# Output bias added in the first MoE's loop, attention's two matrices multiplied once, gated additions a step ahead

### What is the reference?

```python
# x: (8, 1024, 256), D = 256; every product in float32
xn = layernorm(x)
x = x + ssm_block(xn) + moe_0(xn)      # ssm_block: scan, layernorm, gelu, @ W_out.T + b_out, + xn
                                       # moe_0: 8 experts, top 2, and a shared expert
xn = layernorm(x)
x = x + attention(xn) + moe_1(xn)      # moe_1: 8 experts with 1024 hidden, top 2, limited capacity

def attention(x):                      # one head; the softmax runs over the axis of heads
    ...
    attention = softmax(attn_logits, axis=1)          # an axis of length 1: every weight is 1
    values = einsum('bhqk,bhkd->bhqd', attention, v)  # so: the sum of v over the sequence
    return einsum('bsf,of->bso', values, w_o)
```

### What does the change do?

The output bias is no longer put into the accumulators by a matmul of 33 rows in each step of the end stage; VectorE adds it to `xr` in the first MoE's loop, in the third eighth of a trip, and the store of `xr` is released after that. The matrices Wv and Wo of attention are multiplied once ahead of the first MoE into `wM`, and the product of `xtot` with Wv in the end stage is gone. On VectorE the gated additions of step n + 1 (`end_experts`) are split in two halves around `shift(n)`, followed by `end_hidden(n + 1)`; `end_attention` is moved between the halves.

```diff
@@ ScalarE
             def end_vrep(b):
-                act.wait_ge(sem("val_ps"), b + 1)
+                act.wait_ge(sem("xtot"), b + 1)
                 ...
-                nc.scalar.activation(vrep[:, :, :], bank[2][:, 0:DK].unsqueeze(2).broadcast_to([P, DK, P]), ACT.Copy).then_inc(sem("vrep"), 1)
+                nc.scalar.activation(vrep[:, :, :], xtot[:, :].unsqueeze(2).broadcast_to([P, DK, P]), ACT.Copy).then_inc(sem("vrep"), 1)
@@ TensorE, ahead of the first MoE
-            for j in range(3):
+            for j in (2, 0):
                 ...
-            pe.wait_ge(sem("wT"), 3)
             pe.wait_ge(sem("y_done"), NG)
+            pe.wait_ge(sem("wT"), 1)
+            for kd in range(DK):
+                for m in range(DK):
+                    last = nc.tensor.matmul(bank[7][:, kd * D:(kd + 1) * D], raws[1][:, m, kd * P:(kd + 1) * P], waT[:, m, :],
+                                            start=(m == 0 and kd == 0), stop=(m == DK - 1), skip_group_check=True)
+            last.then_inc(sem("wT_ps"), 1)
+            pe.wait_ge(sem("wT"), 2)
@@ TensorE, end stage
                 for a in range(4):
-                    if a % 2 == 0:
-                        nc.tensor.matmul(bank[4 + a // 2][:, :].rearrange("p (c d) -> p c d", c=2), one_r[:, :],
-                                         bo_r[:, :].unsqueeze(1).broadcast_to([33, 2, D]), start=True, stop=False, skip_group_check=True)
                     for k in range(DK):
-                        nc.tensor.matmul(out_bank(a), gT4[:, k, a * P:(a + 1) * P], woT[:, k, :], start=False, stop=False, skip_group_check=True)
+                        nc.tensor.matmul(out_bank(a), gT4[:, k, a * P:(a + 1) * P], woT[:, k, :], start=(k == 0 and a % 2 == 0), stop=False, skip_group_check=True)
...
-            def end_val(b):
-                pe.wait_ge(sem("xtot"), b + 1)
-                for m in range(DK):
-                    for k in range(DK):
-                        last = nc.tensor.matmul(bank[2][:, m:m + 1], wvT[:, k, m * P:(m + 1) * P], xtot[:, k:k + 1], start=(k == 0), stop=(k == DK - 1))
-                last.then_inc(sem("val_ps"), 1)
...
-                    last = nc.tensor.matmul(bank[3][:, 0:D], vrep[:, k, :], waT[:, k, :], start=(k == 0), stop=(k == DK - 1))
+                    last = nc.tensor.matmul(bank[3][:, 0:D], vrep[:, k, :], wM[:, k, :], start=(k == 0), stop=(k == DK - 1))
@@ VectorE, first MoE's loop
                 if a == 0:
                     dve.wait_ge(sem("xr_in"), n * 16 + 16)
                     z.run(v.tensor_tensor(xr[:, :, :], xr[:, :, :], xn[:, ds(n * 4, 4), 0:D], ALU.add))
-                    dve.sem_inc(sem("xr_sum"), 1)
                 elif a < 5:
                     z.mark(v.bn_stats(zst[:, a - 1, :], yb[:, ds(n * 4 + (a - 1), 1), :].rearrange("p o d -> p (o d)")))
+                if a == 2:
+                    z.run(v.tensor_tensor(xr[:, :, :], xr[:, :, :], bo[:, :].unsqueeze(1).broadcast_to([P, 4, D]), ALU.add))
+                    dve.sem_inc(sem("xr_sum"), 1)
@@ VectorE, end stage
-            def end_experts(n):
+            def end_experts(n, k):
                 r = n % 2
-                dve.wait_ge(sem(f"xg_in{r}"), n // 2 * 16 + 16)
-                dve.wait_ge(sem(f"yl_in{r}"), n // 2 * 16 + 16)
-                for k in range(2):
-                    for a in range(4):
-                        ...
-                    y.settle()
+                if k == 0:
+                    dve.wait_ge(sem(f"xg_in{r}"), n // 2 * 16 + 16)
+                    dve.wait_ge(sem(f"yl_in{r}"), n // 2 * 16 + 16)
+                for a in range(4):
+                    ...
+                y.settle()
...
+            end_hidden(0)
+            for k in range(2):
+                end_experts(0, k)
             for n in range(2 * NB):
+                more = n + 1 < 2 * NB
                 b = (n - 3) // 2
-                end_hidden(n)
-                end_experts(n)
                 for u in ending(n - 2):
                     end_slots(u)
                 end_sum(n)
                 stats(n)
                 if n % 2 == 0 and n:
                     end_tokens(n // 2 - 1)
+                if more:
+                    end_experts(n + 1, 0)
                 shift(n)
+                if more and n % 2 and b >= 0:
+                    end_attention(b)
+                if more:
+                    end_experts(n + 1, 1)
+                    end_hidden(n + 1)
                 for u in ending(n - 1):
                     end_choose(u)
-                if n == 2 * NB - 1:
-                    end_slots(NU - 2)
-                if n % 2 and b >= 0:
-                    end_attention(b)
+            end_slots(NU - 2)
+            end_attention(NB - 2)
```

More of the change, by code:

```diff
@@ L204, in bass_ssm_moe_then_attention_moe @@
         woT = sb("woT", [P, DK, D], f32, cE1)
-        wvT = sb("wvT", [P, DK, D], f32, cE1)
+        wM = sb("wM", [P, DK, D], f32, cE1)
         waT = sb("waT", [P, DK, D], f32, cE1)
@@ L232, in bass_ssm_moe_then_attention_moe @@
         wg1 = sb("wg1", [P, DK, 32], f32, cE)
-        bo_r = sb("bo_r", [33, D], f32r, cE)
-        bo_h = sb("bo_h", [33, D], f32r, cE)
-        one_r = sb("one_r", [33, P], f32r, cE)
+        sb("egap", [P, 2 * D + P], f32, cE)
         xsum = sb("xsum", [P, DK, NB, TB // 2], f32, cE)
@@ L1226, in eight @@
                         pe.wait_ge(sem("wdn_in"), 16)
+                        pe.wait_ge(sem("wT"), 3)
                     if not first or a >= 3:
@@ L1355, in _ @@
                 b = (n - 3) // 2
-                if n == 0:
-                    pe.wait_ge(sem("bo_r"), 1)
                 end_out(n)
-                if n % 2 and b >= 0:
-                    pe.wait_ge(sem("hT4"), n + 1)
-                    end_val(b)
                 if more:
@@ L1369, in _ @@
                 if n % 2 and b >= 0:
+                    pe.wait_ge(sem("hT4"), n + 1)
                     end_att(b)
@@ L1386, in _ @@
             end_lx(n)
-            end_val(NB - 1)
             end_ranks(NU - 1)
@@ L1738, in _ @@
                 spread(t)
-            for j, w in enumerate((woT, wvT, waT)):
-                dve.wait_ge(sem("wT_ps"), j + 1)
+            for n, (w, j) in enumerate(((waT, 2), (woT, 0), (wM, 7))):
+                dve.wait_ge(sem("wT_ps"), n + 1)
                 v.tensor_copy(w[:, :, :].rearrange("p k d -> p (k d)"), bank[j][:, :]).then_inc(sem("wT"), 1)
@@ L1804, in _ @@
                 expert0(q, q, 0)
+            dve.wait_ge(sem("shared_in"), 64)
             with dve.Fori(1, Q0 // 8) as t:
-                z.enter(t, 19, 1)
+                z.enter(t, 20, 1)
                 for a in range(8):
@@ L1841, in end_hidden @@
                 v.tensor_tensor(hT4[:, :], sl4[:, :], bank[3][:, :], ALU.mult).then_inc(sem("hT4"), 1)
-            def end_experts(n):
+            def end_experts(n, k):
                 r = n % 2
-                dve.wait_ge(sem(f"xg_in{r}"), n // 2 * 16 + 16)
-                dve.wait_ge(sem(f"yl_in{r}"), n // 2 * 16 + 16)
-                for k in range(2):
-                    for a in range(4):
-                        y.mark(v.scalar_tensor_tensor(out=xg[:, r, a, :], in0=yl[:, r, a, k, :], scalar=gates[:, n * 4 + a, k:k + 1],
-                                                      in1=xg[:, r, a, :], op0=ALU.mult, op1=ALU.add))
-                    y.settle()
+                if k == 0:
+                    dve.wait_ge(sem(f"xg_in{r}"), n // 2 * 16 + 16)
+                    dve.wait_ge(sem(f"yl_in{r}"), n // 2 * 16 + 16)
+                for a in range(4):
+                    y.mark(v.scalar_tensor_tensor(out=xg[:, r, a, :], in0=yl[:, r, a, k, :], scalar=gates[:, n * 4 + a, k:k + 1],
+                                                  in1=xg[:, r, a, :], op0=ALU.mult, op1=ALU.add))
+                y.settle()
             def end_sum(n):
@@ L1927, in _ @@
             dve.wait_ge(sem("ey"), Q0)
[L1928 to L1937, removed]
             dve.wait_ge(sem("consts1"), 9)
```

### What does the profiler show before the change?

One profiled execution on the slowest core, in us unless ns is written; L12 is line 12 of the kernel. 1 busy time (PEld: TensorE's weight loads), 2 busy tenths in 40 slices (PEclk: granted clock), 3 DMA queues, 4 the chain that ended last, 5 costly groups with the idle time before them and its releaser, 6 DMA issues. The chain is left out here.

```text
span 1607.1 us, 35258 instructions
## 1 busy us (share of the span) xinstructions
PE 1496.8 (93%) x11617; PEld 1279.5 (80%) x11619; DVE 1011.3 (63%) x2538; ACT 647.1 (40%) x1489; POOL 835.2 (52%) x782
## 2 busy tenths in 40 slices
PE   6788899999999999999639999999999999999996
PEld 6687888788888666666439989889988989988995
DVE  5674122377776567778835866768586775866663
ACT  4855012366666676565422232222222232232231
POOL 2127776366666316657743645455563554546432
PEclk8999579999999999999759999999999999999998
DMA  6314569777776536759333233122322323233210
GB/s 166 107 33 147 170 208 281 202 238 236 236 236 229 184 120 195 235 183 273 128 122 96 79 109 97 63 80 79 112 79 65 99 68 112 83 100 102 66 47 33
DMA packets 164482, 221.06 MB, mean 138 GB/s; under 512 B 30053, under 2 KB 126381, under 8 KB 164353
## 3 DMA queue, kind: packets, MB, share of 16 engines
q1 hardware_dynamic: 124560, 118.62, 25.5%
q0 software_dynamic: 35680, 100.41, 17.8%
q10 hardware_dynamic: 4112, 0.26, 0.2%
HBM read 133.14 MB, written 87.84 MB: 138 GB/s over the span
## 5 line engine op out<-in xcount | busy, mean ns | idle before, releaser
L971 ACT ACTIVATE hf<-bank,b1c 128x512 f32<-128x512 f32 x256 | 176.3, 689 | 540.9 <-PE bank L1409 453.9
L1422 PE MATMUL bank<-w2h,hTh 128*128 128x256 f32 x1024 | 292.3, 285 | 0.0
L1422 PE MATMUL bank<-w2h,hTl 128*128 128x256 f32 x1024 | 289.7, 283 | 0.0
L1422 PE MATMUL bank<-w2l,hTh 128*128 128x256 f32 x1024 | 289.7, 283 | 0.0
L657 POOL DMA_INDIRECT out_dram<-fp,idxu x128 | 131.3, 1025 | 219.8 <-DVEq L2022 182.7
L2006 DVE TENSOR_TENSOR hTl<-hf,hTh 128x512 fp32r<-128x512 f32 x256 | 237.7, 928 | 8.8
L649 POOL DMA_INDIRECT fp<-out_dram,idxu x128 | 136.2, 1064 | 172.9 <-issue 94.1
L1409 PE MATMUL bank<-fTh,w1h 128*128 128x512 f32 x512 | 206.0, 402 | 7.3 <-issue 4.7
L1409 PE MATMUL bank<-fTl,w1h 128*128 128x512 f32 x512 | 203.1, 397 | 0.0
L1409 PE MATMUL bank<-fTh,w1l 128*128 128x512 f32 x512 | 202.4, 395 | 0.0
L1422 PEld LDWEIGHTS bank<-w2l,hTh 128*128 128x128 f32 x1024 | 196.5, 192 | 0.0
(11 more groups left out here) (309 smaller groups left out, 2722.9 us busy)
## 6 DMA issues: line engine op xcount, KB each, us to landing
er<-dispatched SPq DMA_DIRECT2D x34, 518.0 KB, 4.1
fr<-dispatched SPq DMA_DIRECT2D x32, 518.0 KB, 3.8
th<-conv_kernels SPq DMA_DIRECT2D x32, 512.0 KB, 5.9
yl<-expert_rows SPq DMA_DIRECT2D x16, 1024.0 KB, 7.9
wr<-in_L_ffn_w_dram POOLq DMA_DIRECT2D x14, 1024.0 KB, 6.1
xr<-in_L_attn_x_dram SPq DMA_DIRECT2D x16, 512.0 KB
x_and_norm<-xr SPq DMA_DIRECT2D x16, 512.0 KB, 2.7
xg<-x_and_norm SPq DMA_DIRECT2D x16, 512.0 KB, 4.4
```

Of the source, the lines that this page charges most:

```text
L971: nc.scalar.activation(hf[:, j % 2, :], bank[2 + j % 2][:, :], ACT.Relu, bias=b1c[:, ds(e, 1), j]).then_inc(sem("hf"), 1)
L1422: last = nc.tensor.matmul(o, x, y[r][:, j, :], start=(j == 0 and i == 0 and a % 2 == 0), stop=(j == HK - 1 and i == 2), skip_group_check=True)
```

### How fast was the old version?

| | |
|---|---|
| median of 3 runs | 1609.07 us (1608.39 to 1613.48) |
| profiled execution | 1608.7 us, span 1607.1 us |
| TensorE matmul busy | 1496.8 us (93%) |
| VectorE busy | 1011.3 us (63%) |
| ScalarE busy | 647.1 us (40%) |
| GpSimd busy | 835.2 us (52%) |
| window 450 to 500 us (first MoE's loop) | PE 50.00, DVE 35.97, ACT 32.72, POOL 33.29 us |
| window 720 to 760 us (end stage) | PE 36.79, DVE 31.44, ACT 24.42, POOL 27.89 us |
| window 800 to 840 us (between end stage and second MoE) | PE 12.95, DVE 15.37, ACT 9.40, POOL 22.71 us |

### What did the forecast say?

TensorE was taken to bound the first MoE's loop, and TensorE with GpSimd's dispatches the end stage. About 23 us gained there against 14 us lost in the loop gave about 9 us less: 1600 us, 8 in 10 between 1588 and 1612.

### What happened to the run time?

Change in run time: +3.7%.

The changed kernel is slower: 1670.10 us as the median of 8 runs (1665.52 to 1673.72), against 1609.48 us before, a ratio of 1.0371 with a 95% interval of 1.0354 to 1.0389. The forecast was 1600 us and 1588 to 1612 us. The profiled execution took 1675.97 us, span 1674.4 us.

A forecast was written before the change was run, and what follows sets the result against it.

The forecast's parts named there:

- the cost in the first MoE's loop (0.9 us a trip, 14 us in all): First MoE's loop, bounded by TensorE: the second VectorE addition delays eh and its transpose, losing 0.9 us in each trip.
- The step that was dismissed: First MoE's loop: later xr store delays next er load, 29 us lost, 18 gained, 1620 us; slower by over 0.3%: 0.13.
- the gain in the end stage (about 23 us): End stage: TensorE could save 28 us; GpSimd's last part starts about 20 us earlier and shortens by about 3.
- the 7.3 us in which TensorE waited for `hT`: End stage: TensorE's 7.3 us wait for VectorE's hT goes, as hT is made a step ahead.
- its terms, 14, 6.5, 7.3 and about 2 us: End stage, TensorE savings: bias products 14, xtot product 6.5, hT wait 7.3, bias row preparation about 2; given as 28 us.
- GpSimd's tail: End of end stage: GpSimd's dispatch ends last, at 820.2 us; TensorE's final part waits; about 5 us idle over last hundred.

### Why was the prediction wrong?

The main cause: in the first MoE's loop the store of `xr` was released later, and SyncE, which waits for that release, has the next load of `er` (the rows that the routed experts work on) behind it. TensorE then waits for `er` in every trip. With only this order turned round (the load ahead of the wait and the store, VectorE unchanged) the kernel takes 1625.0 us, 1.23% over the kernel before, in place of 3.71%. About 40 of the 60 us of loss hang on this order.

- **Step that failed, the cost in the first MoE's loop (0.9 us a trip, 14 us in all).** The path was right as far as it went: the bias addition of 1.21 us delays `eh` (the gate product that TensorE transposes next), and TensorE stands 1.01 us for it. Its price was too low, and the second path was left to the unlikely case. Against the kernel with the whole change except in this loop, which was put back as before and so left the bias out (1599.1 us), the late release alone, with no addition, costs 27.4 us (1626.5 us), and the addition with the late release, but with the load of `er` out of their way, 25.9 us (1625.0 us). The change as it is costs (1.0371 - 0.9956) x 1607 = 67 us, 13 us more than these two together. The addition moves the release another 1.2 us back, and TensorE's mean wait for `er` goes from 11.1 / 13 = 0.85 us to 21.4 / 11 = 1.9 us a trip.
- **The step that was dismissed.** The forecast named SyncE's queue, with the load of `er` behind the later store, as the strongest way to the slower side, with a loss of 1.8 us a trip in all and 1620 us. That was the right mechanism with too small a size: the loop went from 227.6 to 295.7 us, 4.3 us more in each of the 16 trips. The trace of before held what was needed. The store was issued at 512.59 us and the next `er` load at 514.46 us, 1.87 us apart; in the changed kernel, where the load had to follow the store, it went out 1.07 us behind it (436.81 and 435.74 us). So a store more than about 0.8 us later pushed the load back, an estimate from these rows. The load took 4.1 us to land in the median, so at about 518.6 us, and its first transpose began at 519.63 us: another 1 us to spare. Against that, two eighths of a trip are 3.2 us (two tiles of 1.62 us), with the addition of 1.2 us on top.
- **What the later release did to the load.** In the changed kernel the load went out 2.4 us after the bias addition began (434.44 us); with the load first it went out 1.3 us before that addition began (433.48 and 434.75 us): 3.6 us of delay, for a load that TensorE then waited 2.05 us for. SyncE stood up to 13.1 us at the store, and the load followed only then. The Trainium skill, "DMA: Bandwidth & Descriptors", "Anatomy of one DMA — SWDGE (gpsimd) path", states that DMA engines do not wait on semaphores, and that any wait happens on the issuing sequencer before dispatch. By that rule a wait for one transfer delays every transfer behind it in that program, and the traces agree, here with SyncE as the issuer: in every trip the load went out 1.1 us behind the store.
- **A stall costs more than its length.** The stall behind the addition is 1.0 us, yet with the load of `er` out of the way the loss is 25.9 / 16 = 1.6 us a trip. The step from one group of routed gate and up products to the next on TensorE is 1.62 us in the undisturbed part of a trip. In the kernel with the load first it is 2.98 us across the stall, and 1.91 and 2.01 us in the two steps behind it in one trip, 1.83 and 1.81 us in the next. Why the steps behind it are slow wasn't isolated; the granted clock there was 1.00.
- **Step that failed, the gain in the end stage (about 23 us).** The products that went were sized well: TensorE's busy time in the stage fell from 237.1 to 215.8 us. But the stage became only 5.0 us shorter, and all of the change beside the loop is worth 7.6 us (1599.1 us with the loop put back, against 1606.7 us). The forecast also counted the 7.3 us in which TensorE waited for `hT` (the shared expert's gate product, from VectorE) as saved. That wait did go, down to 0.7 us, but TensorE's wait for VectorE's choice of experts went from 1.6 to 27.7 us. The forecast let only GpSimd keep back a part of the gain (and its terms, 14, 6.5, 7.3 and about 2 us, add up to 30 us and not to 28).
- **What took the gain in the end stage** was the length of VectorE's part of the steps with a choice: the sum, the norm, the gated additions, `hT` and the choice. With the loop put back as before, moving the choice ahead of the additions gave nothing (1602.0 us), since 19.7 us of wait for `hT` took its place. Leaving half of the gated additions out, 1.68 us a step and 27 us of VectorE's work in all, gave 11 us (1588.0 us). VectorE was not busy all through: it waited for TensorE's shared product, 22.5 us in the stage after the change (16.7 us of it in steps without a choice) and 12.8 us before. The reordering did hide GpSimd's power function (VectorE's wait for it fell from 24.3 to 7.6 us), but the time went into these waits. The sign was there before: in seven steps with a choice TensorE already waited, up to 1.8 us, for `hT`, so VectorE was there at least as long as TensorE, and the reordering did not make its work shorter (198.1 us busy before, 198.5 after).
- **A part of the gain went to TensorE's clock.** The shared product took 37.3 us in the end stage after the change and 32.9 us before, for the same 128 matmuls; in four steps it took 3.4 to 3.6 us instead of 1.9 us, behind waits for the choice, and VectorE waited the other 5.8 of its 22.5 us for these four. The 4.4 us are inside the 215.8 us; what they cost the stage wasn't separated.
- **GpSimd's tail** was read rightly in the main: its last dispatches run without a gap and TensorE waits 24.5 us for the second MoE's rows behind them, as before (24.4 us). Its idle time for VectorE from 720 to 820 us in the trace of before is 8.8 us, not about 5. It did not set the pace ahead of it: with half of the additions left out it did the same 158.4 us of work in a stage 18 us shorter.

The Trainium skill, "Perfetto Trace Analysis", "Optimization Strategies", says that when the matmul engine idles for others, the engines that block the critical path are the ones to optimise. The end stage agrees: 21 us less work on TensorE, with VectorE only reordered, brought 7.6 us, and 27 us less on VectorE another 11 us.

What stays open: the product of the two attention matrices ahead of the loop may cost up to 2.6 us (first transpose of `er` at 306.3 instead of 303.7 us), but the variants that have it start the loop between 303.0 and 306.5 us, so no cost of it is shown. How much GpSimd's tail keeps back from a still shorter chain wasn't tried.

### What carries over to other kernels?

When work is added in front of a semaphore, follow the semaphore to the queue that waits for it and ask which transfer stands behind that wait; the price is the delay of that transfer beyond its slack, and not only the length of the new instruction. When work is taken from the busiest engine, compare the chain of the next one per step before the gain is counted: an engine that already makes the busiest one wait in some steps is likely the next limit. A moved wait with the same total is a sign that the order is not the cause.

### What was not expected of the hardware?

- TensorE's clock fell at some of the new waits. In the changed kernel it waited 3.54 us for the choice and did the shared product behind it in 3.62 us; behind a wait of 2.42 us (at 780.04 us) the same product took 1.89 us. The granted clock was 1.00 from 680.0 to 683.4 us, ahead of the long wait, and 0.50 from 689.45 to 692.90 us, under the product: 1.2 GHz instead of 2.4 GHz. The granted clock of the 20 us around it (its third number from the right) has a mean of 0.83:

```profile
687.94 0.29 PE L1332 MATMUL bank<-mb,tri 128*128 128x128 bf16 x1 [3.54 <-DVEq L1892]
...
689.45 3.62 PE L1297 MATMUL bank<-sdn,hT 128*128 128x256 f32 x8
...
780.87 1.89 PE L1297 MATMUL bank<-sdn,hT 128*128 128x256 f32 x8
```
```profile
680.00:700.00 20.00, 16.41 (x89) 12.35 (x88) 14.08 (x51) 10.54 (x24) 10.69 (x11) 0.83 0.69 233
```

- The same load of `er` (518 KB) took longer to land in the changed loop: 4.8 us in the median against 4.1 us before, though the loop as a whole moved less data per second (176 against 233 GB/s). In the trips shown it stands 1.07 us behind the 512 KB store, against 1.87 us in the kernel before; whether that is the reason wasn't isolated.
